# Attention that starts on 512 prepared tokens, with the rest of the preparation between its units

### What is the reference?

```
mod = silu(c) @ wmod; sa, ca, ga, sb, cb, gb = its six rows (ga, gb kept at least 0.25 in size)
h = layernorm(x) * (1 + ca) + sa
k, q, v = h @ Wk, h @ Wq, h @ Wv              # 16 heads of 8
k, q = layernorm(k) * kln_w + kln_b, layernorm(q) * qln_w + qln_b      # per head
attn = softmax(causal(q k^T / sqrt(8))) v
x = x + ga * (attn @ Wo + bo)
h = layernorm(x) * (1 + cb) + sb
probs = softmax(h @ router_w); each token goes to its best expert, first come first served, 256 places
y = relu(h @ w1[e] + b1[e]) @ w2[e] + b2[e]
out = x + gb * gate * y
```

### What was edited?

The heads are stacked in two groups of eight in place of four of four (`QUADS`, `PAIRS`). Ahead of the first unit only the first batch is normalised and projected, and only the terms of its first 512 tokens are split and copied. The terms of its other half, and everything for the second batch, are steps of `SIDE`: transposes, modulation, projections, squares on GpSimd, the inverse deviation by Newton steps on VectorE in place of ScalarE's square root, splits, and modulation rows. Stage 0 of the router moves from units 30-54 to 60-76, the zeroing of the dispatch buffers from unit 8 to 24. Loads are put in another order and over three queues; the stack's constant rows come by DMA from a small tile in place of two large memsets. The third terms of the first half are formed on VectorE, not GpSimd, and GpSimd issues the copies of the first group's k. The row-maxima way works by halves.

```diff
-    QUADS = 4
+    QUADS, PAIRS = 2, 4
+    HALF = T // 2
-    AT = [(30, 0, "turn"), (32, 0, "project"), (34, 0, "rstd"), (36, 0, "centre"), (38, 0, "modulate"),
-          (42, 0, "turn_h"), (46, 0, "logits"), (54, 0, "counts"),
+    AT = [(60, 0, "turn"), (62, 0, "project"), (64, 0, "rstd"), (66, 0, "centre"), (67, 0, "modulate"),
+          (68, 0, "turn_h"), (70, 0, "logits"), (76, 0, "counts"),
-    SIDE = {1: ("rows", 0), 8: ("bias", 0), 10: ("parts", 0), 14: ("parts", 1), 20: ("parts", 2), 24: ("parts", 3),
-            40: ("bias", 1)}
+    SIDE = {0: ("parts", 0), 2: ("parts", 1), 3: ("xn", 2), 4: ("b1", 0), 6: ("xT", 2), 10: ("qk", 0), 14: ("qk", 1),
+            16: ("v", 2), 17: ("var", 0), 18: ("xn", 3), 21: ("var", 1), 24: ("xT", 3), 25: ("newton", 2), 27: ("scale", 0),
+            28: ("qk", 2), 29: ("scale", 1), 32: ("parts", 2), 34: ("qk", 3), 36: ("parts", 3), 37: ("var", 2),
+            38: ("v", 3), 40: ("mod", 0), 41: ("var", 3), 42: ("mod", 1), 43: ("newton", 3), 47: ("scale", 2), 51: ("scale", 3),
+            52: ("parts", 4), 56: ("parts", 5), 54: ("rows", 0), 58: ("bias", 0), 59: ("bias", 1)}
+    SQUARES_AT = {14: 0, 18: 1, 32: 2, 38: 3}
-    ZERO_FIRST, ZERO_UNITS = 8, 3
+    ZERO_FIRST, ZERO_UNITS = 24, 2
 ...
 # SyncE, behind the loads
+            fill_spare(sp, 0)
 ...
+            sp.wait_ge(q_1, 1)
+            stack_part(sp, 0, 0, 0, 0, 0)
+            sp.wait_ge(q_2, 1)
+            stack_part(sp, 0, 0, 0, 0, 1)
+            sp.wait_ge(q_3, 1)
+            stack_part(sp, 0, 0, 0, 0, 2)
+            sp.wait_ge(q_3, 2)
+            for a in range(2):
+                for part in range(3):
+                    stack_part(sp, 0, 1, 0, a, part)
 ...
+            sp.wait_ge(b_3, 2)
+            for quad in range(QUADS):
+                for a in range(2):
+                    for part in range(3):
+                        stack_part(sp, 0, quad, 1, a, part)
 ...
 # GpSimd, among the masks of the units
+                    if n in SQUARES_AT:
+                        k = SQUARES_AT[n]
+                        pool.wait_ge(p_cp, k + 1)
+                        if k >= 2:
+                            pool.wait_ge(q_var, 4 + k - 1)
+                        raw = qkn[:, 2 * k % NT:2 * k % NT + 2, :, :].rearrange("p t a d -> p (t a d)")
+                        nc.gpsimd.tensor_tensor(sq[:, k % 2, :], raw, raw, ALU.mult).then_inc(p_sq, 1)
 ...
+            pool.wait_ge(q_1, 2)
+            stack_part(pool, 0, 0, 0, 1, 0, st_g)
+            pool.wait_ge(q_2, 2)
+            stack_part(pool, 0, 0, 0, 1, 1, st_g)
+            pool.wait_ge(q_3, 2)
+            stack_part(pool, 0, 0, 0, 1, 2, st_g)
 ...
 # ScalarE ahead of the units
+            modulate(0, psN)
+            square(0, psS[0][:, 0, :])
+            square(1, psS[0][:, 1, :])
+            modulate(1, psV)
+            deviations(0)
+            copy_v(0, psO[1])
+            square(2, psM)
+            affine(0)
+            affine(1)
+            second(0)
+            square(3, psV)
+            second(1)
+            copy_v(1, psN)
 ...
 # VectorE, side steps
+            def newton(half):
+                k = 2 * (half - 2)
+                dve.wait_ge(q_var, 4 + k + 2)
+                v = var[:, k:k + 2, :].rearrange("p a c -> p (a c)")
+                cols = slice(64 * k, 64 * k + 128)
+                rsqrt(v, 1.0 / HD, v, std[:, cols], rt2[:, :], rstd[:, cols])
 ...
 # TensorE, a side step: every fill of psM waits for the reads of the fill before
+            def fill(kind, k):
+                psM_read(filled[0])
+                filled[0] += 1
 ...
+                elif kind == "qk":
+                    pe.wait_ge(x_h, k // 2 + 1)
+                    project_qk(psM, 2 * k).then_inc(p_mm, 1)
+                elif kind == "v":
+                    pe.wait_ge(x_h, k - 1)
+                    project_v(psM, 4 * (k - 2)).then_inc(v_pe, 1)
```

More of the change, by code:

```diff
@@ L135, in adaln_block, with psM_fills @@
     TOKENS_AT = {FIRST[r] + TOKEN_UNIT: r - 1 for r in range(1, NR)}
-    assert B == 2 and NT == 8 and len(set(SIDE)) == len(AT) + 7 and not set(TOKENS_AT) & set(SIDE)
+    assert B == 2 and NT == 8 and len(SIDE) == len(AT) + SIDES and not set(TOKENS_AT) & set(SIDE)
     ROUTER_EXP = {n + 6: stage for n, stage, step in AT if step == "logits"}
[L138 to L151, removed]
+    SCATTERS = {n: 1 for n in (80, 81, 82, 83, 108, 109, 110, 111, 130, 131, 132, 133)}
+    IN_PSM = []
+    for n in range(0, TOTAL, 2):
+        IN_PSM += [SIDE[m] for m in (n, n + 1) if m in SIDE and (
+            SIDE[m] in ON_PE or SIDE[m][0] in ("parts", "b1", "xT", "qk", "v", "mod"))]
+        IN_PSM += [("tokens", TOKENS_AT[m]) for m in (n, n + 1) if m in TOKENS_AT]
+    IN_PSM += [("tokens", NR - 1)] + [(STAGES - 1, step) for step in STEPS if step != "modulate"]
+    assert len(set(IN_PSM)) == len(IN_PSM)
+    def psM_fills(n):
+        return sum(len([m for m in (k, k + 1) if m in SIDE and SIDE[m] in IN_PSM])
+                   + len([m for m in (k, k + 1) if m in TOKENS_AT]) for k in range(0, n, 2))
     UNITS = [(half, e) for half in range(SPE) for e in range(E)]
@@ L281, in adaln_block @@
             "p (b f c) -> p b f c", b=2, f=FC)
-        ye = sb("ye", [P, NY, D])
+        ye = sq[:, 0, :].rearrange("p (y d) -> p y d", y=NY)
         yw = gsign[:, :, :, :].rearrange("p b i d -> p (b i) d")
         b2b = xn
[L287 to L290, removed]
+        l_c = sem("l_c")
+        l_x = [sem("l_x0"), sem("l_x1"), sem("l_xb1")]
+        l_w = sem("l_w")
+        l_ln = sem("l_ln")
+        l_wv = sem("l_wv")
+        l_lnb = sem("l_lnb")
+        l_b1 = sem("l_b1")
+        l_wm = [sem("l_wm_cols"), sem("l_wm_rows")]
         l_late = sem("l_late")
@@ L330, in adaln_block @@
         c_mr = sem("c_mr")
+        x_nr = sem("x_nr")
+        x_pe = sem("x_pe")
+        x_h = sem("x_h")
+        p_mm = sem("p_mm")
+        p_cp = sem("p_cp")
+        p_sq = sem("p_sq")
+        p_n = sem("p_n")
+        v_pe = sem("v_pe")
+        v_c1 = sem("v_c1")
         b_pe = sem("b_pe")
@@ L337, in adaln_block @@
         m_ch = sem("m_ch")
-        st_d = [[sem(f"st_d{b}_{q}") for q in range(QUADS)] for b in range(B)]
-        st_g = [sem(f"st_g{q}") for q in range(QUADS)]
+        st_d = [[[sem(f"st_d{b}_{q}_{half}") for half in range(2)] for q in range(QUADS)] for b in range(B)]
+        st_g = sem("st_g")
         v_set = sem("v_set")
@@ L345, in adaln_block @@
         m_p = sem("m_p")
-        m_d = [sem(f"m_d{b}") for b in range(B)]
+        m_d = [sem(f"m_d{i}") for i in range(2 * B)]
         s_mm = sem("s_mm")
@@ L384, in read_flag, with stack_part @@
             return engine.snap(register)
-        def stack_part(engine, b, quad, part, placed):
-            for a in range(2):
[L389 to L398, removed]
+        def stack_part(engine, b, quad, half, a, part, placed=None):
+            order = (Q_PART, K_PART)[a]
+            cols = slice(HALF * half, HALF * half + HALF)
+            rows = slice(P // QUADS * quad, P // QUADS * (quad + 1))
+            for n in range(TERMS):
+                if order[n] == part:
+                    engine.dma_start(stack[b][n:P:ROWS, a, PAIRS * quad:PAIRS * (quad + 1), cols],
+                                     parts[rows, a, part, cols]).then_inc(placed or st_d[b][quad][half], 16)
@@ new lines, in fill_spare, with stack_there @@
+        def fill_spare(engine, b):
+            engine.wait_ge(k_sp, 2)
+            for a in range(2):
+                for n in range(TERMS, ROWS):
+                    engine.dma_start(stack[b][n:P:ROWS, a, :, :].rearrange("p h (r t) -> p (h r) t", t=HALF),
+                                     spare[n:P:ROWS, a:a + 1, :].to_broadcast([P // ROWS, 2 * NP, HALF])
+                                     ).then_inc(k_st[b], 16)
+        def stack_there(engine, b, quad, half):
+            engine.wait_ge(k_st[b], 16 * 2 * (ROWS - TERMS))
+            if (b, quad, half) == (0, 0, 0):
+                engine.wait_ge(st_d[b][quad][half], 16 * TERMS)
+                engine.wait_ge(st_g, 16 * TERMS)
@@ L409, in _ @@
[L409 to L418, removed]
+            x0 = x[0].rearrange("(t p) d -> p t d", p=P)
@@ L421, in _, with stack_shift @@
             sp.dma_start(rw[:, :], router_w).then_inc(l_late, 16)
-            def stack_shift(b):
-                sp.wait_ge(m_p, 3 * (b + 1))
+            def stack_shift(b, half):
+                i = 2 * b + half
+                sp.wait_ge(m_p, 3 * (i + 1))
                 for n in range(3):
[L426 to L436, removed]
+                    sp.dma_start(stack[b][SHIFT_ROWS[n]:P:P // 2, 0, :, HALF * half:HALF * half + HALF],
+                                 mparts[:, n, :]).then_inc(m_d[i], 16)
+            sp.wait_ge(q_1, 1)
[8 more added lines that the diff above has]
+                    stack_part(sp, 0, 1, 0, a, part)
             sp.wait_ge(c_fl, 1)
@@ L439, in _ @@
             with sp.If(general != 0):
```

(213 more changed lines are left out.)

534 lines of the change are left out of this document (251 added, 283 removed).

### What does the profiler show before the change?

The page is one execution under the profiler, slowest core; times in us unless marked ns, Lnnn a source line. Parts: engine busy times, 40 slices in busy tenths (PEclk is TensorE's granted clock), DMA queues, the critical chain, the costliest instruction groups (busy, mean ns, idle before and its releaser), DMA issues.

```text
span 250.4 us, 7303 instructions
## 1 busy us (share of the span) xinstructions
PE 201.8 (81%) x2789; PEld 135.2 (54%) x2789; DVE 147.7 (59%) x533; ACT 180.8 (72%) x257; POOL 113.5 (45%) x192
## 2 busy tenths in 40 slices
PE   0397569495888999999599999999989739989970
PEld 0376556142443444443146657757757528989960
DVE  6878798752386569420012885655472466889960
ACT  2458856977489899999789898899999723434420
POOL 8600364357140505045546562373344210768783
PEclk9999558679799999999979999999999975999997
DMA  5400017343776034344422232234231052253342
GB/s 153 133 1 0 0 44 182 98 98 93 194 171 230 27 96 103 95 103 107 109 65 65 65 109 65 64 113 125 57 108 38 3 131 83 36 108 35 31 36 20
DMA packets 24925, 21.26 MB, mean 85 GB/s; under 512 B 3486, under 2 KB 20399, under 8 KB 24884
## 3 DMA queue, kind: packets, MB, share of 16 engines
q1 hardware_dynamic: 21812, 18.17, 27.3%
q0 software_dynamic: 3072, 2.54, 6.6%
HBM read 8.13 MB, written 5.34 MB: 54 GB/s over the span
## 4 chain that ended last, share of the span: by engine, by line
PE 56%; DVE 17%; ACT 12%; issue 7%; DMA 4%; POOL 1%; SPq 1%; POOLq 1%; ACTq 0%; DVEq 0%
PE psV L1429 21%; PE psS L1397 11%; ACT pbuf L711 8%; PE psS L1280 5%; PE psS L1522 5%; PE psM L1577 2%; PE psM L1463 2%; PE psM L1468 2%; PE psM L1473 2%; PE psS L1577 2%; PE psM L1443 2%; DMA dispatched_last<-h,slot 1%; DMA stack<-dispatched_last 1%; ACT xn L615 1%; DMA b1r<-in_L_ffn_b 1%
## 5 line engine op out<-in xcount | busy, mean ns | idle before, releaser
L711 ACT ACTIVATE pbuf<-psS 128x1024 f32<-128x1024 f32 x144 | 135.7, 1057 | 16.2 <-PE psS L1397 10.3
L570 POOL TENSOR_SCALAR_AFFINE_SELECT pbuf<-pbuf 128x256 f32<-128x256 f32 x128 | 53.7, 440 | 84.2 <-ACT pbuf L711 83.2
L1429 PE MATMUL psV<-pbuf,vz 128*18 128x128 f32 (+1 forms) x1760 | 79.3, 315 | 1.0 <-DVE ots L1000 1.0
L1429 PEld LDWEIGHTS psV<-pbuf,vz 128*18 128x18 f32 x1760 | 45.7, 99 | 26.4 <-issue 17.5
L1397 PE MATMUL psS<-stack 64*128 64x256 bf16 (+3 forms) x480 | 48.9, 305 | 11.9 <-issue 6.4
L1397 PEld LDWEIGHTS psS<-stack 64*128 64x128 bf16 x480 | 17.4, 95 | 38.2 <-ACT pbuf L711 17.5
L593 POOL DMA_INDIRECT out<-ye,back x16 | 25.0, 1565 | 7.1 <-issue 4.2
L731 ACT ACTIVATE qkn<-psS,b1c 128x128 f32<-128x128 f32 x32 | 10.0, 363 | 17.6 <-PE psS L1522 17.4
L1000 DVE COPY ots<-psV 128x512 f32<-128x512 f32 x8 | 5.5, 689 | 25.0 <-PE psV L1429 25.0
L1522 PE MATMUL psS<-xeT,stack 128*128 128x128 f32 x128 | 19.0, 296 | 0.7 <-DVE xeT L1153 0.7
L556 POOL DMA_INDIRECT dispatched<-h,slot x14 | 13.8, 984 | 9.3 <-DVE slot L1123 5.7
(11 more groups left out here) (205 smaller groups left out, 270.0 us busy)
## 6 DMA issues: line engine op xcount, KB each, us to landing
stack<-parts SPq DMA_DIRECT2D x88, 64.0 KB, 2.1
stack<-in_L_ffn_w SPq DMA_DIRECT2D x32, 128.0 KB
dispatched<-zeros SPq DMA_DIRECT2D x8, 132.0 KB, 2.0
dispatched_last<-zeros SPq DMA_DIRECT2D x8, 132.0 KB, 1.9
xe<-dispatched SPq DMA_DIRECT2D x4, 264.0 KB, 4.0
xt<-in_L_attn_x SPq DMA_DIRECT2D x2, 512.0 KB, 3.8
stack<-spare SPq DMA_DIRECT2D x4, 256.0 KB, 6.1
out<-xt SPq DMA_DIRECT2D x3, 256.0 KB, 2.5
```

The lines of the kernel that those rows point to most:

```text
L570: ins = nc.gpsimd.affine_select(out=v, in_=v, compare_op=ALU.is_ge, fill=0.0, base=0, pattern=[[0, 2], [1, P]], channel_multiplier=-1)
L711: nc.scalar.activation(pbuf[n % NPB][:, :, :], psS[n % NPS][:, :, :], ACT.Exp).then_inc(s_exp, 1)
L1429: ins = T_.matmul(psV[r0:r0 + 2 * VW, c[0] * P:(c[0] + len(c)) * P], vz[:, b * NT + j, p // 4, p % 2 * 2 + g, z:z + 2 * VW], src[:, at[0]: ...
```

### What were the times without the change?

| | |
|---|---|
| time, median of 3 runs | 252.8 us (250.74 to 254.58) |
| profiled execution: its own time | 252.25 us |
| its span | 250.4 us |
| TensorE / ScalarE / VectorE / GpSimd busy | 81% / 72% / 59% / 45% |
| mean granted TensorE clock | 0.919 of full |

### What did the forecast say?

ScalarE's exponentials were taken to set the attention's pace, with TensorE nearly as full. From 252.8 us, 18 us off for the earlier start and 6 us added to the attention gave about 240.5 us, range 233 to 250.

### What happened to the run time?

The edit cost 2.0% of the run time.

The change made the kernel slower: 257.28 us (median; 255.05 to 258.08) against 252.48 us for the kernel before, timed beside it. The ratio is 1.020, with a 95% interval of 1.0104 to 1.0295, so 1 to 3% slower. Some executions of one and the same kernel were slower than its others; the ratios leave them out, and so does the median of the run with the fills cut short in the change's order (three of its ten; 253.5 us with them, 252.4 without). The profiled execution took 257.37 us, with a span of 255.6 us.

A forecast was written before the change was run, and what follows sets the result against it.

The forecast's parts named there:

- The earlier start: Preparation before the first score matmul: first scores at about 28 us, 18 us earlier than in the kernel before.
- The tail keeps its length: The stretch after the attention phase: claimed to stay as long as before, so no term in the sum.
- I charge 6 us net to the attention: Attention phase: an estimated 10 us of TensorE work moved between units, charged at 6 us net.
- some room: VectorE during attention: 11.28 us busy in 60 to 80 us, so claimed to have space for added work.
- ScalarE's old idle stretch at 60 to 80 us: Attention, behind late stack copies: 6.2 us of ScalarE idling for want of scores, claimed to go partly.
- The second batch's units: Later part of the attention: the forecast gave it no charge of its own beside the 6 us net.
- The prediction's strongest way to end slower: Attention: about 22 inserted steps each hold TensorE 0.9 us, start gains only 13 us: about 260 us; slower overall 0.09.

### Why was the prediction wrong?

The prediction was 240.5 us (233 to 250) with 0.75 for faster; the kernel took 257.3, slower by 2%.

**The earlier start: right in its time, 2 us too large as a gain.** First scores were forecast at about 28 us, 18 us earlier, and came at 28.85 us. The terms were formed by 23.1 us where 21 were forecast, and what follows them took 5.7 us, not 7. The 18 us were counted from 45.8 us, a row of the chain of waits that was taken for the first scores; these stand earlier in TensorE's timeline of the kernel before:

```profile
43.99 0.39 PE L1397 MATMUL psS<-stack 64*128 64x512 bf16 x2 [0.45 <-DVE qkn L844]
```

The first exponential came at 29.5 us instead of 45.3, so the gain was 15.8 us.

**The tail keeps its length: right.** From the last exponential to the end it is 53.5 us, before 53.1.

**"I charge 6 us net to the attention": the step that failed.** From the first exponential to the last, the attention took 172.6 us instead of 152.0, 20.6 us longer. With the 15.8 us of the start and 0.4 of the tail this makes the profiled spans' difference of 5.2 us. The 6 us had been weighed as TensorE's extra work, 10 us, part of it hidden. That size was near: with the same work in a better order the 72 units of the first batch took 5.5 us more than before. VectorE was passed over with the remark that it had some room. In busy time it had, at 60.5 us in the 93.3 of the first batch's units (0 to 71). What counted was the order in its queue. TensorE waited 12.1 us behind VectorE in that stretch, where the kernel before waited 2.1, and after the longer of these waits its clock was granted at the lower level, so that the same 16 value matmuls took 1.91 us for 1.06.

**The main cause that the runs showed is that order.** With the same work in another order (modulation rows and biases away from the splits, the second Newton step behind the copy of a round's sums, the first normalisation in VectorE's empty time ahead of the units, the fill of the experts' first biases later) the kernel took 247.4 us, 9.9 less than the change and 2.2% faster than the kernel before (1.6 to 2.8%). The first batch's units fell from 93.3 to 82.9 us: TensorE's idle time from 13.7 to 8.6 us, the waits behind VectorE in it from 12.1 to 6.5, and its busy time for the same 942 instructions from 79.6 to 74.3 us, at a granted clock of 0.95 instead of 0.88. With 4.7 us of TensorE's added fills cut out in that better order, the gain was only 1.4 us (246.0); cut out in the change's order, 4 to 5 us (252.4). So the fills' own length is the smaller part, but where the order was bad it was paid about in full.

**ScalarE's old idle stretch at 60 to 80 us "should partly go": right, and replaced.** TensorE's idle time up to 63.3 us (3.75 us in the kernel before, no releaser shown, just behind the issue of the stack's last copies) is gone, but the waits behind VectorE stand in its place: in all, TensorE idles for 13.7 us of the first batch's units instead of 10.9.

**The second batch's units: put at nothing.** Stage 0 of the router moved from units 30 to 54 to units 60 to 76, its scatters from units 62 to 65 to 80 to 83, among the masked units. Units 72 to 91 took 27.4 us instead of 22.3. With stage 0 brought forward to units 42 to 66 in the better order, that stretch fell from 28.7 to 24.6 us, which shows that most of the loss is stage 0's; but units 46 to 71 grew from 24.5 to 31.9 us, and the kernel took 253.4 us. The 5 us were the price of the room that the splits had taken.

**The prediction's strongest way to end slower** (22 steps, each holding TensorE 0.9 us, 20 us in all, 260 us) named the engine that waits and came near the attention's 20.6 us, but that size is luck: the waits behind VectorE were 12.1 us, at a few places and not at every step (ScalarE's larger gaps were 2.6, 2.9, 1.7, 1.9 and 4.7 us), and the rest was the clock, the fills and stage 0. Its start, 13 us earlier, was 15.8.

The 20.6 us add up as follows: 10.4 in the first batch's units that the better order gives back, 5.5 there that it does not (7.8 us more of TensorE's work, 2.3 us less idle), 5.1 in units 72 to 91, and 0.4 less in the others. What stays open is whether any order gives back the 5.5 and the 5.1: with stage 0 moved forward the loss came back elsewhere. With the modulation rows in four pieces, in the run with stage 0 brought forward, a 4.2 us wait went and the time fell by 2.5 us, so single waits are not worth their full length either.

### What carries over to other kernels?

Work moved into the gaps of a phase is not priced by the busy time of the engines that take it: walk through the queue of the engine that hands results back, and ask at each handoff what stands ahead of it. Put long runs of small steps behind the copy that the bounding engine waits for, not ahead of it, and try the same work in another order before judging the idea. A step moved out of one full stretch must have a stretch to go to: price that one by the same rows.

### What did the runs show of the hardware that was not expected?

Waits of TensorE of 2 to 4 us were paid twice, by themselves and by the clock after them: in the first batch's units the clock's part of the reordering's gain (5.3 us) was as large as that of the idle time (5.1 us). The Trainium skill, "TensorE: Matmul & The Clock Gate", section "What's actually happening", gives the two levels as 1.2 and 2.4 GHz with the lower as the default that activity lifts; the matmuls' 1.91 and 1.06 us are a factor of 1.8 apart, near the two that the levels would give.

Indirect DMAs on GpSimd held masks behind them: in the change, the four scatters of stage 0 (0.98 to 1.09 us each) ran between masks, and TensorE waited for the masks 1.13, 0.74 and 0.42 us. The first of the three, in the timelines of GpSimd and TensorE:

```profile
138.84 1.09 POOL L584 DMA_INDIRECT dispatched<-h,slot  x1 [1.92 <-DVE slot L1193]
139.95 0.76 POOL L598 TENSOR_SCALAR_AFFINE_SELECT pbuf<-pbuf 128x256 f32<-128x256 f32 x2
```

```profile
140.86 0.63 PE L1523 MATMUL psV<-pbuf,vz 128*18 128x128 f32 x16 [1.13 <-POOL pbuf L598]
```

At unit 72, where the code of the row maxima is jumped over, TensorE stood idle with no releaser shown: 2.67 us in the kernel before, 2.79 in the change, 3.19 in the better order. That it is the jump wasn't tested.
